# Rows of the last feed-forward split before they are turned, and turned by a DMA queue instead of TensorE

## What was changed

The normalised rows are split while tokens are still on the partitions, both halves into one tile. A DMA transpose issued by SyncE turns both at once into a second tile, which the up-projection reads. The four TensorE transposes per group are gone. The sums of squares, which alternated between two banks, stay in bank KA for all groups. The lists of all engines are put in a new order (some hundred lines are moved; nothing is added to them but the issues of SyncE).

```diff
-        hiD, loD = two("hiD", [P, GC], F16), two("loD", [P, GC], F16)
+        halves = two("halves", [P, 2, GC], F16)
+        turned = two("turned", [P, 2, GT, P], F16)
...
-        FEW = 2
-        def ss_of(g):
-            return bank(KA if g < FEW else KE, 0, P), bank(KA if g < FEW else KE, P, P)
+        ss_ps, ssT_ps = bank(KA, 0, P), bank(KA, P, P)
+        def turned_ready(eng, g):
+            if g >= 0:
+                eng.wait_ge(turned_sem[g % 2], 16 * (g // 2 + 1))
...
+            def turn_halves(g):                                  # SyncE
+                sp.wait_ge(Dd["hi"], g + 1)
+                sp.wait_ge(Dd["lo"], g + 1)
+                need(sp, Dd["fc_mm"], HC * (g - 1))
+                sp.dma_start_transpose(turned[g % 2][:, :, :, :].rearrange("p a k r -> p (a k) r"),
+                                       halves[g % 2][:, :, :].rearrange("p a n -> p (a n)")).then_inc(turned_sem[g % 2], 16)
...
-            for g in range(LAST):
-                store(g)
-            for b in range(2):
-                store_half(LAST, b)
+            turn_halves(0)
+            turn_halves(1)
+            turn_halves(2)
+            store(0)
+            turn_halves(3)
+            turn_halves(4)
+            store(1)
+            turn_halves(5)
+            store(2)
+            turn_halves(6)
+            store(3)
+            turn_halves(7)
+            store(4)
+            store(5)
+            store(6)
+            store_half(7, 0)
+            store_half(7, 1)
...
             def high_half(g):                                    # ScalarE
-                act.wait_ge(Dd["xT_mm"], g + 1)
-                need(act, Dd["fc_mm"], HC * (g - 1))
-                act.activation(hiD[g % 2][:, :], xTD_ps, ACT.Copy).then_inc(Dd["hi"], 1)
+                act.wait_ge(Dd["xn"], g + 1)
+                turned_ready(act, g - 2)
+                act.activation(halves[g % 2][:, 0, :], xnD[g % 2][:, :], ACT.Copy).then_inc(Dd["hi"], 1)
...
             def low_half(g):                                     # VectorE
                 dve.wait_ge(Dd["hi"], g + 1)
-                need(dve, Dd["fc_mm"], HC * (g - 1))
-                dve.tensor_tensor(loD[g % 2][:, :], xTD_ps, hiD[g % 2][:, :], ALU.subtract).then_inc(Dd["lo"], 1)
+                turned_ready(dve, g - 2)
+                dve.tensor_tensor(halves[g % 2][:, 1, :], xnD[g % 2][:, :], halves[g % 2][:, 0, :], ALU.subtract).then_inc(Dd["lo"], 1)
...
-            def xT_D(g):                                         # TensorE
-                pe.wait_ge(Dd["xn"], g + 1)
-                if g == 0:
-                    pe.wait_ge(A["hc"], NG)
-                need(pe, Dd["lo"], g)
-                if g <= FEW + 1:
-                    need(pe, Dd["sst"], g - 1)
-                for k in range(GT):
-                    last = pe.transpose(bank(KA, k * P, P), xnD[g % 2][:, k * P:(k + 1) * P], ident[:, :])
-                last.then_inc(Dd["xT_mm"], 1)
...
             def up(g, c):
                 if c == 0:
-                    pe.wait_ge(Dd["lo"], g + 1)
+                    turned_ready(pe, g)
...
-                pe.matmul(o, wfc_q[:, c * P:(c + 1) * P], hiD[g % 2][:, :], start=True, stop=False, skip_group_check=True)
-                pe.matmul(o, wfc_q[:, c * P:(c + 1) * P], loD[g % 2][:, :], start=False, stop=True, skip_group_check=True).then_inc(Dd["fc_mm"], 1)
+                pe.matmul(o, wfc_q[:, c * P:(c + 1) * P], turned[g % 2][:, 0, :, :], start=True, stop=False, skip_group_check=True)
+                pe.matmul(o, wfc_q[:, c * P:(c + 1) * P], turned[g % 2][:, 1, :, :], start=False, stop=True, skip_group_check=True).then_inc(Dd["fc_mm"], 1)
```

More of the change, by code:

```diff
@@ L181, in xattn_ffn_stack @@
         stored = sem("stored")
+        turned_sem = [sem(f"turned{i}") for i in range(2)]
         S0 = {n: sem(f"s_{n}") for n in
@@ L421, in _ @@
             normalise(C, pC, rsC, aC, 7)
+            rstd(Dd, nD, 5)
+            add_out_bias(2)
             rstd_hidden(1)
@@ L583, in _ @@
             units(0, 7)
+            batch_exps(3)
             exps_A(3)
-            batch_exps(3)
+            unit_sums(0)
             key_values(1)
-            unit_sums(0)
+            evac_xT(A, xTA_ps(4), xTA, 4)
+            evac_aT(A, aTA_ps(3), aTA, 3)
             evac_xT(B, xTB_ps, xTB, 1)
-            evac_aT(A, aTA_ps(3), aTA, 3)
+            evac_xT(C, xTC_ps, xTC, 0)
+            exps_A(4)
             units(1, 0)
             units(1, 1)
-            evac_xT(A, xTA_ps(4), xTA, 4)
+            batch_exps(4)
             units(1, 2)
@@ L665, in _ @@
             units(5, 7)
+            evac_xT(C, xTC_ps, xTC, 4)
             fold_norm_weight()
-            evac_xT(C, xTC_ps, xTC, 4)
             unit_sums(5)
+            evac_aT(A, aTA_ps(7), aTA, 7)
+            high_half(1)
             evac_xT(B, xTB_ps, xTB, 6)
-            high_half(0)
             exps_C(4)
-            gelu(0, 0)
             units(6, 0)
+            units(6, 1)
+            high_half(2)
+            units(6, 2)
+            units(6, 3)
             evac_aT(C, aTC_ps, aTC, 4)
[L675 to L678, removed]
             units(6, 4)
@@ L681, in _ @@
             units(6, 6)
+            units(6, 7)
+            out_bias_row()
+            gelu(0, 0)
+            unit_sums(6)
             gelu(0, 1)
-            units(6, 7)
+            evac_xT(C, xTC_ps, xTC, 5)
             gelu(0, 2)
+            evac_xT(B, xTB_ps, xTB, 7)
             gelu(0, 3)
[L686 to L689, removed]
             exps_C(5)
@@ L703, in _ @@
             unit_sums(7)
-            high_half(2)
             gelu(1, 0)
@@ L708, in _ @@
             gelu(1, 2)
+            high_half(3)
             gelu(1, 3)
+            gelu(2, 0)
             evac_xT(C, xTC_ps, xTC, 7)
-            gelu(2, 0)
+            gelu(2, 1)
+            high_half(4)
+            gelu(2, 2)
             exps_C(7)
-            gelu(2, 1)
+            gelu(2, 3)
+            evac_aT(C, aTC_ps, aTC, 7)
+            square(2, 0)
+            gelu(3, 0)
             sum_squared(1)
[L715 to L719, removed]
             square(2, 1)
+            gelu(3, 1)
             square(2, 2)
-            gelu(3, 0)
             square(2, 3)
-            gelu(3, 1)
-            high_half(4)
+            square(3, 0)
+            high_half(5)
             gelu(3, 2)
-            square(3, 0)
             square(3, 1)
-            sum_squared(2)
[L730 to L734, removed]
+            square(3, 2)
+            gelu(3, 3)
+            square(3, 3)
+            gelu(4, 0)
+            square(4, 0)
+            sum_squared(2)
             gelu(4, 1)
-            square(4, 0)
             square(4, 1)
             gelu(4, 2)
-            square(4, 2)
             gelu(4, 3)
-            square(4, 3)
             high_half(6)
             sum_squared(3)
+            square(4, 2)
+            square(4, 3)
             gelu(5, 0)
@@ L794, in norm @@
                 dve.wait_ge(ch["rstd"], g + 1)
-                need(dve, A["hc_mm"] if ch is A else ch["xT_mm"], g - 1)
+                need(dve, A["hc_mm"] if ch is A else Dd["lo"] if ch is Dd else ch["xT_mm"], g - 1)
                 for k in range(GT):
@@ L1040, in _ @@
             tile_max_diagonal(0)
+            aggregate(A, nA, 2)
             row_scale(A, smA, rsA, 0)
-            stats(A, nA, 3)
             batch_max(0)
             batch_shift(0)
+            stats(A, nA, 3)
             key_term(1)
-            aggregate(A, nA, 2)
             row_max_A(1)
-            aggregate(A, nA, 3)
             batch_sum(0)
             batch_scale(0)
-            tile_max(1)
             batch_mean(0)
-            tile_max_diagonal(1)
             fold_mean(0)
             product(0)
-            batch_max(1)
             norm(A, nA, xnA, 2)
             row_scale(A, smA, rsA, 1)
+            tile_max(1)
+            key_outputs(1)
+            unit_biases()
+            tile_max_diagonal(1)
+            aggregate(A, nA, 3)
+            residual_A(0)
+            batch_max(1)
+            unit_bias_output()
             batch_shift(1)
-            unit_bias_output()
-            key_outputs(1)
-            residual_A(0)
             stats(B, nB, 0)
+            key_term(2)
+            row_max_A(2)
+            aggregate(B, nB, 0)
             batch_sum(1)
+            tile_max(2)
             batch_scale(1)
             batch_mean(1)
-            aggregate(B, nB, 0)
+            tile_max_diagonal(2)
             fold_mean(1)
-            key_term(2)
-            row_max_A(2)
             product(1)
+            batch_max(2)
+            norm(A, nA, xnA, 3)
+            row_scale(A, smA, rsA, 2)
+            batch_shift(2)
             norm(B, nB, xnB, 0)
-            tile_max(2)
-            tile_max_diagonal(2)
-            row_scale(A, smA, rsA, 2)
-            stats(A, nA, 4)
-            batch_max(2)
             residual_A(1)
-            batch_shift(2)
-            norm(A, nA, xnA, 3)
```

(240 more changed lines are left out.)

298 lines of the change are left out of this document (124 added, 174 removed).

## The program it belongs to

```python
x = x + _L0_xattn_ref(_layernorm(x), ctx_1024, ...)      # chain A
x = x + _L0_ffn_ref(_layernorm(x), ...)                  # chain B
x = x + _L1_xattn_ref(_layernorm(x), ctx_1024, ...)      # chain C
x = x + _L1_ffn_ref(_layernorm(x), W_fc, ln_w, ln_b, W_proj)   # chains D and E

def _L1_ffn_ref(x, W_fc, ln_w, ln_b, W_proj):            # d 128, h 512
    h = jnp.einsum('btd,hd->bth', x, absmean(W_fc))      # weights become -1, 0, 1
    h = jax.nn.gelu(h, approximate=False)
    h = layernorm(h, ln_w, ln_b)
    return jnp.einsum('bth,dh->btd', h, absmean(W_proj))
```

## Baseline

| | before |
|---|---|
| median of three runs | 184.14 us (183.81 to 184.44) |
| the profiled execution: time, span | 184.08 us, 182.3 us |
| TensorE busy | 173.8 us (95%), 1387 matmuls |
| VectorE busy | 150.4 us (82%), 621 instructions |
| ScalarE busy | 140.0 us (77%), 342 instructions |
| GpSimd busy | 97.3 us (53%), 128 instructions |
| chain that ended last | PE 63%, DVE 19%, POOL 6%, issue 6%, ACT 4% |

### Profiler output for the unedited kernel

How to read it: one execution, slowest core, us unless ns; L and a number is a source line. 1 busy time by engine, 2 the same in 40 slices (tenths; PEclk the granted TensorE clock), 3 DMA queues, 4 the chain that set the end, 5 groups by cost and what they waited for, 6 DMA issues and landing times.

```text
span 182.3 us, 4396 instructions
## 1 busy us (share of the span) xinstructions
PE 173.8 (95%) x1387; PEld 133.7 (73%) x1387; DVE 150.4 (82%) x621; ACT 140.0 (77%) x342; POOL 97.3 (53%) x128
## 2 busy tenths in 40 slices
PE   6989999999999999999999998989899999999993
PEld 5758987867877949679586874667487778877692
DVE  1788999989967987988899979867997977966784
ACT  0558453895978989969998699989979989796800
POOL 2224544643825359374622556774852397388392
PEclk9999999999999999999999999999999999999999
DMA  5993000000000000000000000000100010111013
GB/s 173 323 383 134 4 0 0 5 2 0 4 0 0 4 4 0 2 4 0 0 5 0 0 0 5 0 0 5 58 0 0 4 58 2 63 58 58 4 58 115
DMA packets 5830, 6.97 MB, mean 38 GB/s; under 512 B 560, under 2 KB 4784, under 8 KB 5808
## 3 DMA queue, kind: packets, MB, share of 16 engines
q1 hardware_dynamic: 5664, 6.69, 10.7%
q10 hardware_dynamic: 144, 0.02, 0.1%
HBM read 4.60 MB, written 2.10 MB: 37 GB/s over the span
## 4 chain that ended last, share of the span: by engine, by line
PE 63%; DVE 19%; POOL 6%; issue 6%; ACT 4%; DVEq 0%; POOLq 0%; ACTq 0%
PE ps L1638 11%; PE ps L1401 6%; PE ps L1485 5%; PE ps L1474 4%; PE ps L1463 3%; PE ps L1588 3%; PE ps L1464 3%; PE ps L1589 3%; DVE xnD L797 3%; PE ps L1437 2%; PE ps L1555 2%; PE ps L1504 2%; PE ps L1492 2%; PE ps L1362 2%; PE ps L1380 2%
## 5 line engine op out<-in xcount | busy, mean ns | idle before, releaser
L521 ACT ACTIVATE u<-ps,b_s,cols 128x512 f32<-128x512 f32 x64 | 46.1, 800 | 5.0 <-PE ps L1474 5.0
L1638 PEld LDWEIGHTS ps<-wc,gel 128*128 128x128 f32 x256 | 30.8, 191 | 2.6 <-issue 1.1
L1638 PE MATMUL ps<-wc,gel 128*128 128x129 f32 x256 | 32.4, 276 | 0.0
L538 ACT ACTIVATE gel<-ps 128x512 f32<-128x512 f32 x32 | 18.7, 602 | 3.2 <-PE ps L1589 3.0
L341 POOL TENSOR_TENSOR rsE<-vc,neg_half 128x4 f32<-128x4 f32 x8 | 10.5, 1314 | 12.4 <-DVE vc L1016 12.2
L1485 PE MATMUL ps<-u,pack 128*32 128x512 f32 x128 | 15.7, 600 | 0.5 <-ACT u L521 0.5
L1474 PE MATMUL ps<-xTB,pack 128*128 128x512 f32 x32 | 15.4, 604 | 0.0
L501 ACT ACTIVATE pC<-ps,shC,rstdC 128x64 f32<-128x64 f32 x32 | 12.6, 414 | 3.6 <-DVE shC L822 3.5
L543 ACT ACTIVATE sq<-gel 128x512 f32<-128x512 f32 x24 | 14.3, 631 | 0.1
L328 POOL TENSOR_TENSOR xb<-X,bout 128x512 f32<-128x512 f32 x8 | 10.3, 1289 | 5.9 <-DVE X L882 3.8
L1463 PE MATMUL ps<-w,xTA 128*128 128x128 f32 x64 | 12.7, 280 | 0.6 <-DVE prodT L872 0.6
(11 more groups left out here) (169 smaller groups left out, 466.5 us busy)
## 6 DMA issues: line engine op xcount, KB each, us to landing
X<-in_x SPq DMA_DIRECT2D x8, 256.0 KB, 6.6
out<-X SPq DMA_DIRECT2D x7, 256.0 KB, 2.1
cT<-in_ctxT SPq DMA_DIRECT2D x2, 256.0 KB, 4.4
CTX<-in_ctx SPq DMA_DIRECT2D x2, 256.0 KB, 5.9
pack<-in_pack SPq DMA_DIRECT2D x1, 448.0 KB, 6.3
wqv<-in_wqv SPq DMA_DIRECT2D x1, 256.0 KB, 4.4
wfc<-in_wfc SPq DMA_DIRECT2D x1, 256.0 KB, 6.6
wpj<-in_wpj SPq DMA_DIRECT2D x1, 256.0 KB, 6.6
```

The source lines that it names most:

```text
L521: act.activation(u[:, c, :], s_ps[be], ACT.Relu, bias=b1_s[:, c:c + 1], scale=col(C_U1 + c)).then_inc(B["u"], 1)
L538: act.activation(gel[g % 2][:, c, :], bank((KP, KQ)[c % 2]), ACT.Gelu).then_inc(Dd["gel"], 1)
L1638: last = pe.matmul(o_pair[pair_of(g)][:, k // 2, k % 2, :], gel[g % 2][:, c, k * P:(k + 1) * P], wc[:, c, :], start=c == 0, stop=c == HC - ...
```

## Forecast, written ahead of the run

The prediction took TensorE to bound the kernel: of 4.4 us of removed matmuls some is lost to ScalarE and the reshuffled order, 2.9 us come back, 184.1 - 2.9 = 181.2 us, range 178.8 to 186.5.

## Timing with the edit

The kernel now needs 1.4% less time.

| | before | after |
|---|---|---|
| median | 184.24 us (183.81 to 184.44, 4 runs) | 181.18 us (181.0 to 181.93, 4 runs) |
| ratio to before, 95% interval | 1 | 0.9857 (0.9829 to 0.9884) |
| the profiled execution's span | 182.3 us | 180.0 us |
| TensorE matmuls | 1387 | 1355 |
| start of chain C's last residual add | 142.2 us | 142.1 us |

The account below looks back on a forecast made before the run.

Parts of the forecast that it names:

- TensorE bounds the kernel: From 130 to 170 us TensorE is busy 9.65 to 10.00 of every 10 us, its chain of waits nearly all matmuls.
- The 4.4 us of work removed: Last feed-forward: eight sets of four identity matmuls, one set per group, at about 0.55 us each, leave TensorE.
- Some of it lost to ScalarE: Part of the 4.4 us is lost because ScalarE is then close to full; no separate size given.
- The reshuffled order as a cost: Part of the 4.4 us is lost to the reshuffled order of the work; no separate size given.
- 8 us for a transfer to land: A group's transfer can leave after the up-projections of two groups earlier, about 8 us before TensorE notices.
- 3 to 6 us for the transfer, and hidden: The turned 256 KB transfer per group on SyncE takes 3 to 6 us, an estimate without a row, and is hidden.
- The last 14 us: From the up-projections' end at 168 us, a chain of ScalarE, GpSimd and VectorE that the change leaves alone.
- The strongest way to a slower kernel: Transfer of 10 us or more; each of the last four groups waits about 1.5 us; near 190 us; slower 0.24.

## Review

### Why the prediction was right, and where its steps were not

The prediction was 181.2 us with a range of 178.8 to 186.5; measured were 181.18 us. The direction and the size came out, but two of the steps were wrong and others only partly right. The size is in part luck: the 1.5 us that the prediction took off the 4.4 us were not worked out from anything, and one of the two reasons given for them, the order, was wrong.

**The main cause.** The kernel became faster, by 3.1 us of the medians, because 32 identity matmuls left TensorE in an order of the work that can use the time. With matmuls as long as all eight sets put back into the changed kernel, and everything else as changed, it took 183.83 us beside 183.8 of before: the whole saving was gone. With nothing at all turning the rows, neither matmuls nor a transfer, the old order of the lists took 185.14 us and the new order 181.73, beside 183.71 of before. So the saving needs both. The old order without turning was also slowed by a step that had to be moved (VectorE's first low half), by an estimate of 0.6 us from one trace; but behind chain C's last residual add, some 40 us after that step, it took 40.1 us with the sets and 40.1 without.

**TensorE bounds the kernel: right, but incomplete.** The step rested on TensorE's share of 96 to 100% and a chain that is nearly all matmuls. Both are true, and yet in the old order removing that work brought nothing. The chain shows the longest path and not how close the next one is. With the work removed the chain ran through VectorE's halves and variances and GpSimd's power, and the stretch was as long as before; so that path must have been nearly as long already, which is inferred and not measured. In the changed kernel TensorE does not bound the stretch from 130 to 141 us either: its chain lies on ScalarE there.

**The 4.4 us of work removed: right.** The sets in the chain were 0.44 to 0.63 us long, 2.8 us for the last five. Put back into the changed kernel, the last five cost 1.9 us and the first three 1.5 us by the timed runs (0.7 us by the profiles); all eight together cost 2.6 us by the ratios. So the price of 4.4 us was about 3, near the 2.9 us that were expected to come back.

**Some of it lost to ScalarE: supported.** The prediction took off part of the 4.4 us because ScalarE would then be close to full. It is busy 9.93 of the 10 us ahead of 140 us, and three further copies on it, 1.9 us in all, made the changed kernel 1.8 us slower. How much of the 4.4 us was lost there was not measured.

**The reshuffled order as a cost: wrong.** The prediction took some of the 4.4 us as lost to the new order. It is what lets them through: with nothing turning the rows it is worth 3.4 us (185.14 against 181.73). With the transfer in the old order the kernel took 189.97 us, 3.5% more than before; with it in the new order, 1.4% less.

**8 us for a transfer to land: wrong.** The step took the transfer to be gated by the up-projections of two groups earlier, which free its buffer. What gates it in seven of the eight groups is the halves, which stand in the lists shortly before their use. (The transfer of group 5 waited behind a store in SyncE's list: its low half was ready at 147.4 us, the store went at 149.25 and the transfer at 149.74 us.) In the old order with the transfer the low half of group 3 was ready at 143.05 us and its up-projection stood still until 146.22 us. In the new order that low half is made from 133.1 us on, 7 us ahead of its up-projection. Even there the transfer of group 6 leaves only at 154.79 us and lands 1.3 us ahead of its first matmul, where 8 us to land would have left about 5.

**3 to 6 us for the transfer, and hidden: right, at its low end.** It measured 3.0 to 3.1 us in each of the eight and at most 4.7 us in the other kernels that have it, and leaving it out of the changed kernel gave 181.73 us, no faster than with it.

**The last 14 us: right in size, misread in place.** The step let them begin at the end of the up-projections. What ends there is the last matmul of the chain of waits, the first up-projection of the last group; from it to the end of the span it is about 14.2 us after (165.8 to 180.0) and 14.3 us before (168.0 to 182.3). The up-projections themselves go on until 171.8 us before and 168.6 us after.

**The strongest way to a slower kernel.** For that the prediction named a transfer of 10 us or more, ending near 190 us. A transfer of 3 us is enough if the order gives it no lead: that took the kernel to 190 us.

What stays open is which of the moves in the new order shortened VectorE's and GpSimd's loop. From 141 us to the last matmul of the chain the waits of VectorE for GpSimd's power are 1.3 us in the changed kernel and 2.1 us both before and in the old order without any turning; that is a hint at the loop, but no run undid single moves.

### What to carry to other kernels

When an engine is full and the chain of waits is all its own, taking work off it pays only as far as the next chain is shorter. Leave the work out without any replacement first, in the order that stands: if the time does not move, as here, look at the chain that is left, and try the new order with and without the work before counting on the saving. When a step is handed from an engine to a DMA queue, its input has to be made earlier by the whole time to landing (here 3 us for 256 KB, now and then up to 4.7); look for what produces the input, and not only for what frees the buffer.

### What the runs showed of the hardware

- A DMA transpose of 256 KB (128 x 1024 of 16 bit, SBUF to SBUF) took 3.0 to 3.1 us from issue to landing in each of the eight of the changed kernel, beside a median of 2.3 us of a plain store of 256 KB. In the five other kernels with transfers six of forty took 3.5 to 4.7 us; what held those up was not looked into. SyncE was occupied 1.25 us (median) by issuing it, against 0.37 to 0.39 us by a store.
- In one stop of TensorE of 3.2 us, from 143.0 to 146.2 us, the granted clock fell to the 1.2 GHz level; it was full again by 149.7 us, and in between a matmul of 512 columns took 0.63 us for 0.38. The rest of the span grew by 4.6 us in that kernel. The stop itself is 3.2 us; how the slower matmuls and the shorter waits for other transfers share what is left was not measured.
- For the halves of 128x512, ScalarE took 636 ns from SBUF and 597 ns from PSUM, VectorE 688 and 683 ns.
